# Two attention layers of a graph network: four mask buffers by head, one exponential, a cut last strip

## The edit

Four mask buffers instead of three, of 3126 columns instead of 3200. A head now takes 26 units of the buffers: 25 tiles and one, `room`, in which DVE puts the head's sums; so `sums` and `src_part` go, DVE's wait for the store goes, and ACT waits for the store at tile 3, whose buffer held the last head's sums. The last target tile is 54 columns wide, and PE does one matmul with zeros a head for the rest of its PSUM rows. POOL has five parts of five tiles. The exponentials of the terms are made in place.

The table and the sums lie by head in DRAM: one head's slice is 128 pieces of 1700 bytes; a strip of all eight heads is 1024 pieces of 340 bytes instead of 128 of 2720. For the second attention's one head the pieces stay.

The second attention gets a phase `scaled_sums`. A target's common factor cancels in the division, so e can be max(near, exp(far + row)), with `near` an exponential per source and `row` made in `target_shares`: one exponential on ACT, one max-and-multiply on DVE, the same matmuls, and no end of a strip at which the engines meet. The old `store_rows` and `gat_sums` stay behind it for the wide path.

In the closing layers the last strip is 565 columns (512 and 53).

```diff
@@ -73,11 +73,11 @@
-MASKS = 3
+MASKS = 4
...
-V_PARTS = ((0, 7), (7, 13), (13, 19), (19, 25))
+V_PARTS = tuple((lo, lo + PERIOD) for lo in range(0, TILES, PERIOD))
@@ aggregate_strip @@
+    live = min(SW, N_NODES - i * SW)
...
-                for lo, hi in halves(SW):
+                for lo, hi in halves(live):
@@ gat_linear @@
-                    sp.dma_start(g.table[:, i * STRIP:(i + 1) * STRIP, :],
-                                 tab[:, i % 2].rearrange("p t h c -> p t (h c)")).then_inc(stored[i % 2], 16)
+                    sp.dma_start(g.table[:, :, i * STRIP:(i + 1) * STRIP, :].rearrange("h p t c -> p h (t c)"),
+                                 tab[:, i % 2].rearrange("p h t c -> p h (t c)")).then_inc(stored[i % 2], 16)
@@ target_shares @@
+                if g.n == 2:
+                    link(ins)
+                    link(dve.tensor_scalar(g.att[:, 1, :], g.att[:, 1, :], k.top[:, 0:1], 0.0, ALU.add, ALU.max))
+                    dve.tensor_scalar(g.att[:, 1, :], g.att[:, 1, :], SLOPE - 1.0, None, ALU.mult)
@@ new @@
+def scaled_sums(nc, k, g):
+    w1 = D + 1
+    per_bank = BANK // w1
+    SLOTS = STRIP
...
+        tab = m.sb("tab", [P, TILES, w1], F32)
+        row = m.sb("row", [P, NP], F32)
+        e = m.sb("e", [P, SLOTS, SW], F32)
+        near, far = m.sb("near", [P, TILES], F32), m.sb("far", [P, TILES], F32)
+        sums = m.sb("sums", [P, 2, STRIP, w1], F32)
+        acc = m.ps("acc", [P, 2, 2 * BANK])
...
+        def each_step(eng, fn, j, between=None):
+            for s in range(SLOTS):
+                fn(j * TILES + s, s, s)
+            if between:
+                between()
+            with eng.Fori(0, TILES // SLOTS - 1) as u:
+                for slot in range(SLOTS):
+                    fn(u * SLOTS + (j * TILES + SLOTS + slot), u * SLOTS + (SLOTS + slot), slot)
+        with nc.Block() as block:
+            @block.sync
+            def _(sp):
+                def load_row(i):
+                    sp.dma_start(row[:, i * SW:(i + 1) * SW], g.scale_row[0, i * SW:(i + 1) * SW]
+                                 .partition_broadcast(P)).then_inc(row_in[i], 16)
+                def load_tab(i):
+                    at = slice(i * STRIP, (i + 1) * STRIP)
+                    sp.dma_start(tab[:, at, :], g.table[0, :, at, :]).then_inc(tab_in[i], 16)
+                load_row(0)
+                for i in range(STRIPS):
+                    load_tab(i)
+                for i in range(1, STRIPS):
+                    load_row(i)
+                for j in range(STRIPS):
+                    sp.wait_ge(acc_out, j + 1)
+                    sp.dma_start(g.sums[0, :, j * STRIP:(j + 1) * STRIP, :], sums[:, j % 2]).then_inc(stored[j % 2], 16)
...
+            @block.scalar
+            def _(act):
+                nc.scalar.activation(near[:, :], g.att[:, 0, :], ACT.Exp, bias=k.top[:, 2:3]).then_inc(near_ready, 1)
+                act.wait_ge(far_ready, 1)
+                for j in range(STRIPS):
+                    act.wait_ge(row_in[j], 16)
+                    def step(n, s, slot):
+                        act.wait_ge(steps_done, n + 1)
+                        act.nop(nofuse=True)
+                        nc.scalar.activation(e[:, slot, :], row[:, j * SW:(j + 1) * SW], ACT.Exp,
+                                             bias=far[:, bass.ds(s, 1)]).then_inc(exps, 1)
+                    each_step(act, step, j)
+            @block.vector
+            def _(dve):
+                dve.tensor_scalar(far[:, :], g.att[:, 4, :], k.top[:, 3:4], None, ALU.add).then_inc(far_ready, 1)
+                dve.wait_ge(near_ready, 1)
+                def finish(j):
+                    dve.wait_ge(steps_done, SLOTS + (j + 1) * TILES)
+                    if j > 1:
+                        dve.wait_ge(stored[j % 2], j // 2 * 16)
+                    for c in range(0, STRIP, per_bank):
+                        c1 = min(STRIP, c + per_bank)
+                        at = c // per_bank * BANK
+                        ins = dve.tensor_copy(sums[:, j % 2, c:c1, :], acc[:, j % 2, at:at + (c1 - c) * w1]
+                                              .rearrange("p (t c) -> p t c", c=w1))
+                    ins.then_inc(acc_out, 1)
+                for j in range(STRIPS):
+                    def step(n, s, slot):
+                        dve.wait_ge(exps, n + 1)
+                        dve.nop(nofuse=True)
+                        dve.scalar_tensor_tensor(
+                            out=e[:, slot, :], in0=e[:, slot, :], scalar=near[:, bass.ds(s, 1)],
+                            in1=one(k.C[:, :, j * SW:(j + 1) * SW], s),
+                            op0=ALU.max, op1=ALU.mult).then_inc(weights, 1)
+                    each_step(dve, step, j, (lambda: finish(j - 1)) if j else None)
+                finish(STRIPS - 1)
+            @block.tensor
+            def _(pe):
+                pe.sem_inc(steps_done, SLOTS)
+                for j in range(STRIPS):
+                    if j > 1:
+                        pe.wait_ge(acc_out, j - 1)
+                    def step(n, s, slot):
+                        if j == 0 and slot == 0:
+                            if isinstance(s, int):
+                                pe.wait_ge(tab_in[0], 16)
+                            else:
+                                for i in range(1, STRIPS):
+                                    pe.wait_ge(tab_in[i], 16)
+                        pe.wait_ge(weights, n + 1)
+                        for c in range(STRIP):
+                            ins = pe.matmul(acc_tile(j, c), e[:, slot, c * P:(c + 1) * P], one(tab, s),
+                                            start=isinstance(s, int) and s == 0 and c % per_bank == 0, stop=False,
+                                            skip_group_check=True)
+                        ins.then_inc(steps_done, 1)
+                    each_step(pe, step, j)
@@ branch_sums @@
-        mask = m.sb("mask", [P, MASKS, NP], BF16)
+        mask = m.sb("mask", [P, MASKS, LIVE], BF16)
...
-        src_part = m.sb("src_part", [P, 2, TILES * heads], F32)
-        sums = m.sb("sums", [P, TILES, 2, w1], F32)
+        low = m.sb("low", [P, TILES // PERIOD, heads], F32)
...
+        UNITS = TILES + 1
+        assert 2 * UNITS % MASKS == 0
+
         def slot(e, s):
-            return (e * TILES + s) % MASKS
...
+            return (e * UNITS + s) % MASKS
+
+        def freed(h, s):
+            before = s - MASKS if s >= MASKS else s - MASKS + 1
+            return h * TILES + (before + 1 + TILES)
+
+        def room(e, n):
+            flat_room = mask[:, slot(e, TILES), :].bitcast(F32)
...
-                        sp.dma_start(tab[:, :, :], g.table[:, :, bass.ds(h * w1, w1)]).then_inc(tab_in, 16)
+                        sp.dma_start(tab[:, :, :], g.table[bass.ds(h, 1)].rearrange("a p t c -> p (a t) c")
+                                     ).then_inc(tab_in, 16)
...
+                    def store(e, h):
                         sp.wait_ge(added, h + 1)
-                        sp.dma_start(g.sums[:, :, bass.ds(h * w1, w1)], sums[:, :, 0, :]).then_inc(stored, 16)
+                        sp.dma_start(g.sums[bass.ds(h, 1)].rearrange("a p t c -> p (a t) c"), room(e, 1)
+                                     ).then_inc(stored, 16)
...
-                            act.wait_ge(tiles_done, freed(e, h, s))
+                            if s == MASKS - 1:
+                                act.wait_ge(stored, h * 16 + 16)
+                            else:
+                                act.wait_ge(tiles_done, freed(h, s))
...
-                        dve.wait_ge(stored, h * 16 + 16)
+                        both, total = room(e, 0), room(e, 1)
...
+                            if s == 0:
+                                pe.matmul(block_of(e, LAST)[:, 0:half], k.zeros[:, 0:P],
+                                          v[:, 0, 0, :, :].rearrange("p r c -> p (r c)"), start=False, stop=False,
+                                          skip_group_check=True)
...
-                                    ins = pe.matmul(block_of(e, t), mask[:, slot(e, s), t * P:(t + 1) * P],
+                                    wide = cols(t, t + 1)
+                                    ins = pe.matmul(block_of(e, t)[0:wide.stop - wide.start], mask[:, slot(e, s), wide],
@@ gat_nodes @@
-                    sp.dma_start(sums[:, i % 2], g.sums[:, i * STRIP:(i + 1) * STRIP, :]).then_inc(sums_in[i % 2], 16)
+                    sp.dma_start(sums[:, i % 2].rearrange("p h t c -> p h (t c)"),
+                                 g.sums[:, :, i * STRIP:(i + 1) * STRIP, :].rearrange("h p t c -> p h (t c)")
+                                 ).then_inc(sums_in[i % 2], 16)
@@ attention_sums @@
-    g.table = nc.dram_tensor(f"table{n}", [P, TILES, D + heads], F32).ap()
-    g.sums = nc.dram_tensor(f"att_sums{n}", [P, TILES, D + heads], F32).ap()
+    g.table = nc.dram_tensor(f"table{n}", [heads, P, TILES, D // heads + 1], F32).ap()
```

(83 more changed lines are left out.)

51 lines of the change are left out of this document (24 added, 27 removed).

## The program it belongs to

```python
def gat_conv(x, src, dst, W, att_src, att_dst, bias, heads, out_c, concat):
    xh = (x @ W).reshape(N, heads, out_c)
    a_src = jnp.sum(xh * att_src, axis=-1)
    a_dst = jnp.sum(xh * att_dst, axis=-1)
    alpha = jax.nn.leaky_relu(a_src[src] + a_dst[dst], 0.2)
    m = jax.ops.segment_max(alpha, dst, num_segments=N)
    e = jnp.exp(alpha - m[dst])
    s = jax.ops.segment_sum(e, dst, num_segments=N)
    msg = xh[src] * (e / s[dst])[:, :, None]
    return jax.ops.segment_sum(msg, dst, num_segments=N)   # + bias
h = elu(gat_conv(x, s, d, W1, att_src1, att_dst1, b1, heads=8, out_c=16, concat=True))
out = gat_conv(h, s, d, W2, att_src2, att_dst2, b2, heads=1, out_c=128, concat=False)

def sage_conv(x, edge_attr, src, dst, W, b, ew, eb):       # five times, relu between
    agg = segment_sum(x[src] + edge_attr @ ew.T + eb, dst) + x + eb
    return (agg / deg[:, None]) @ W + b
```

## Where the time went without the edit

| What | us |
|---|---|
| median of three runs | 2518.39 |
| the profiled execution | 2503.54 |
| its span, first to last instruction | 2501.4 |
| first attention's sums, 962 to 1517 | 555 |
| second attention's shares and sums, 1610 to 1830 | 220 |
| closing layers, 1895 to the end | 606 |
| PE busy, of the span | 1876.9 (75%) |
| DVE busy | 1497.5 (60%) |
| ACT busy | 1100.2 (44%) |
| POOL busy | 851.1 (34%) |

### Its profile

The page is one execution under the profiler, slowest core; times in us unless marked ns, Lnnn a source line. Parts: engine busy times, 40 slices in busy tenths (PEclk is TensorE's granted clock), DMA queues, the critical chain, the costliest instruction groups (busy, mean ns, idle before and its releaser), DMA issues. The chain is left out here.

```text
span 2501.4 us, 63883 instructions
## 1 busy us (share of the span) xinstructions
PE 1876.9 (75%) x24587; PEld 1492.8 (60%) x24702; DVE 1497.5 (60%) x2352; ACT 1100.2 (44%) x1774; POOL 851.1 (34%) x613
## 2 busy tenths in 40 slices
PE   4799999539999634767777771288816999999996
PEld 2698999426666434667667671277814555555554
DVE  6898999165666535888888885399971110110113
ACT  1455555105554316888888881198910110110100
POOL 0999897035554505656655600000031000000000
PEclk8899999669999867999999996599968999999998
DMA  1100000121111111123213112301020000000001
GB/s 48 37 14 13 13 14 13 28 62 39 41 42 41 32 61 37 35 36 35 34 30 30 15 31 60 106 16 27 10 80 14 9 7 6 6 8 4 13 15 41
DMA packets 134984, 75.13 MB, mean 30 GB/s; under 512 B 65226, under 2 KB 122863, under 8 KB 134512
## 3 DMA queue, kind: packets, MB, share of 16 engines
q1 hardware_dynamic: 131415, 69.13, 12.0%
q0 software_dynamic: 3328, 2.56, 0.6%
HBM read 53.01 MB, written 18.66 MB: 29 GB/s over the span
## 5 line engine op out<-in xcount | busy, mean ns | idle before, releaser
L1946 ACT ACTIVATE branch_mask<-branch_row,att_att 128x3126 bf16<-128x3126 f32 (+1 forms) x208 | 467.5, 2293 | 82.8 <-PE branch_acc L2020 48.0
L2020 PE MATMUL branch_acc<-branch_v,branch_mask 128*128 128x102 bf16 x5000 | 274.2, 213 | 122.5 <-DVE branch_mask L1978 61.7
L427 POOL DMA_INDIRECT swp_slab<-records,e_rows x100 | 331.7, 3317 | 90.3 <-POOLq L108 55.6
L1978 DVE TENSOR_TENSOR branch_mask<-branch_mask,k_C 128x3126 bf16<-128x3126 bf16 (+1 forms) x208 | 303.8, 1491 | 68.8 <-ACT branch_mask L1946 68.3
L2020 PEld LDWEIGHTS branch_acc<-branch_v,branch_mask 128*128 128x128 bf16 x5000 | 243.7, 100 | 139.0 <-DVE branch_mask L1978 73.3
L2278 DVE SCALAR_TENSOR_TENSOR sage_y<-sage_pO,k_rdeg,sage_b 128x128 f32<-128x128 f32 x125 | 34.6, 344 | 470.7 <-PE sage_pO L2203 470.4
L859 PE MATMUL sage_pA<-k_C,k_x_parts 128*128 x2175 | 304.9, 297 | 4.7 <-issue 0.8
L859 PEld LDWEIGHTS sage_pA<-k_C,k_x_parts 128*128 x2250 | 173.1, 98 | 132.1 <-issue 1.6
L2259 ACT ACTIVATE sage_aggT<-sage_pA 128x640 f32<-128x640 f32 x25 | 17.6, 703 | 496.0 <-PE sage_pO L2203 392.6
L351 PE MATMUL swp_pw<-swp_key_hot,swp_low_hot 128*128 128x100 bf16 x1568 | 199.5, 216 | 30.1 <-DVE swp_key_hot L345 30.1
L859 PE MATMUL sage_pA<-k_C,sage_parts 128*128 x1460 | 203.4, 297 | 2.2
(11 more groups left out here) (297 smaller groups left out, 3190.6 us busy)
## 6 DMA issues: line engine op xcount, KB each, us to landing
branch_row<-dst_row SPq DMA_DIRECT2D x24, 384.0 KB
mean_feat<-in_edge_attr SPq DMA_DIRECT2D x100, 72.0 KB, 1.9
branch_row<-dst_row SPq DMA_DIRECT2D x8, 411.0 KB, 6.4
sum_shares<-dst_rows SPq DMA_DIRECT2D x10, 320.0 KB, 5.6
sage_edges<-edgeT SPq DMA_DIRECT2D x25, 122.5 KB
table<-lin_tab SPq DMA_DIRECT2D x5, 340.0 KB, 2.5
branch_tab<-table SPq DMA_DIRECT2D x8, 212.5 KB
att_sums<-branch_sums SPq DMA_DIRECT2D x8, 212.5 KB
```

What stands on the lines that cost most here:

```text
L427: pool.indirect_dma_start(slab[:, t % 2, j * ROW:(j + 1) * ROW, :].rearrange("p e f -> p (e f)"), None, k.records, bass.IndirectOffsetOnAx ...
L1946: nc.scalar.activation(mask[:, slot(e, s), cols(lo, hi)], row[:, cols(lo, hi)], ACT.Relu, bias=g.att[:, 1, bass.ds(h + s * heads, 1)], sca ...
L1978: dve.tensor_tensor(at[:, cols(lo, hi)], at[:, cols(lo, hi)], k.C[:, s, cols(lo, hi)], ALU.min).then_inc(masked, 1)
L2020: ins = pe.matmul(block_of(e, t), mask[:, slot(e, s), t * P:(t + 1) * P], v[:, s, 0:2, :, :].rearrange("p x r c -> p (x r c)"), start=Fals ...
```

## Forecast, written ahead of the run

Bounds: a buffer ring (first attention), DVE with ACT and PE close behind (second), PE (closing layers). -43.4 + 1.2 - 55.1 - 10.7 = -108.0 took the profiled 2503.5 to 2395.5, or 2410 as a median; range 2390 to 2440.

## Measured

Faster: a run takes 4.5% less time than it did.

The changed kernel takes 2403.6 us (median of 4 runs, 2402.6 to 2409.2) against 2517.7 for the kernel before (4 runs, 2512.6 to 2521.1): a ratio of 0.955, with a 95% interval from 0.953 to 0.958. A second comparison gave 2403.9 against 2511.7, 0.956 (0.955 to 0.958). The forecast was 2410, in a range of 2390 to 2440.

A forecast was written before the change was run, and what follows sets the result against it.

The forecast's parts named there:

- First attention: First attention: a fourth buffer opens the 12.46 us ring of ACT waiting for PE to free the direct tile's buffer; -43.4 us.
- Period 11.4: First attention, five tiles from direct to direct: 12.46 us falls to 11.4, floor ACT's 11.16; -5.0 us a head.
- end -4.0: End of the first attention: the 6.1 us wait for 3200 pieces of 68 bytes becomes about 2.1 with 128 pieces.
- The store wait at tile 3: Head's end, first attention: ACT waits for the sums' store, mostly covered by tile 1; +0.3 us a head, +3.9 if uncovered.
- Rival 1: First attention gives its gain back at the head's end, by a late store or DVE losing to POOL; +27, 2437; chance 0.15.
- Rival 4: First attention: mask buffers 6252 bytes apart, off multiples of 64, slow DVE's mask op; +182, about 2593; chance 0.05.
- Second attention: Second attention: PE becomes the bound at 1.116 us a step, stream 143.3 us, PE starting at 1620.8 instead of 1628.57; -55.1.
- The skipped phases: Behind the second attention: two more phases of the wide-range path are stepped over, 3.45 us each; +6.9.
- Layout by head: First table's stores and first sums' loads in 340-byte pieces: +1.2 us a transfer, only the nodes' first load uncovered; +1.2.
- Closing layers: Closing layers, PE the path: 375 matmuls of the last strips go from 128 to 53 columns, 0.0286 us each; -10.7.
- From the profile to the median: Whole kernel: the runs' median, 2518.4, lies 0.6% above the profiled execution, so 2395.5 becomes 2410 for a median.
- the sum's -108.0: Whole kernel: first attention -43.4, layout +1.2, second attention -55.1 and closing layers -10.7 together, from the profiled 2503.5.

## Afterwards

### Why the prediction was right, and where it was not

*First attention: right, with its mechanism.* Predicted -43.4; the stage gave -43.1 between the two first profiles and -45 on the means. Period 11.4 predicted, 11.3 measured (45.2 us for four, mean of the eight heads), cycle 64.1 against 64.06, end -4.0 against -4.0. The store wait at tile 3 was named, put at 0.3 us a head and was to stay under 1 us. It did not: ACT waits 9.7 us in five of the seven heads, and 1.2 to 1.9 a head over the profiles. The part of a head's cycle outside its four periods grew by 0.9 (18.0 to 18.9). That the cycle came out to a tenth is partly luck, since the periods gave 5.5 us a head instead of 5.0. Rival 1 (gain given back) did not come, though DVE is nearly as full as ACT: it waits 15.8 us for ACT in the whole stage.

*Rival 4 (the buffers' places): it did not come.* Buffers 6400 or 6272 bytes apart all have the same offset from a multiple of 64, buffers 6252 apart have four different ones. The operation took 1885 to 1900 ns in the four profiles with 6400, 1908 to 1923 in the seven with 6252, and 1916 with 6272. So the places don't make the difference of some 25 ns either. The Trainium skill (VectorE: DVE Perf Modes, Mode 2×_1P) asks for an alignment of 4 bytes only, and the trace agrees: 6252 is a multiple of 4, and 1916 against 1921 ns is no penalty.

*Second attention: right.* Predicted -55.1; the stage gave -57.0 between the two first profiles. PE's step 1.116 against 1.12, stream 143.3 against 141.6, start 7.8 us earlier against 7.5. The skipped phases were mis-sized: 6.9 against 8.2, because the 3.45 a phase held only the gap and not the 1.5 us that the next stage's first load loses.

*Layout by head: the step that failed.* The text had the five table stores hidden beside DVE's work and priced them at 1.2 us each if they were not; the one on the path was to be the nodes' first load, +1.2. It is the other way round. The reads cost nothing (nodes' stage 32.6 to 32.4 on the means), and stores stand ahead of PE, of ACT and of the stage's end for +5. Two terms failed: the price, 1.37 ns a piece worked out from 68-byte pieces, where the 340-byte ones took (6.3 - 2.5)/896 = 4.2 ns each (2.8 with the 5.0 us of the shortest profile); and the cover, for which the text looked at DVE alone and not at the load of x behind each store on SP. The Trainium skill (DMA: Bandwidth & Descriptors, Specifications) says that transfers under 512 bytes are done by read-modify-write. By it the text gave a far dearer piece. The trace shows such a price for stores and nothing of it for loads, 3.7 us against 3.5.

*Closing layers: right, a little short.* 0.0286 us a matmul predicted, 0.031 measured, -11.5 against -10.7. The stage itself shows -9.8 in the first pair of profiles because of the clock (below).

*From the profile to the median: a term that did not hold.* The sum gave 2395.5 for the profiled execution, and 14.5 us were added because the median lay that far above it. The profiled execution after, 2402.6, is at its own median. The kernel before's profile was shorter than usual and its median of three longer: the three later comparisons gave it medians of 2510.8 to 2511.7 (7 to 11 runs), and from there the sum's -108.0 gives about 2403. So the +14.5 came from two chance values. That 2410 lies only 6 us above the result is partly luck: the +14.5 also made up for what the sum lacked, the +5 of the stores and what came in stages nobody touched. The second linear stage is one of these, +1.8 on the means. It takes 47.4 to 48.2 us in the eight profiles with the first attention's part and 45.3 to 46.8 in the four without, so that part brings it; how it does stays open.

### What to carry to other kernels

A ring of buffers costs what its slowest turn costs: one more buffer was worth 47 us here, until the engines' own work (four tiles of ACT) took over, and that floor could be read from the rows before. When a layout is changed for one reader, look at what is queued behind its writer too, and price writing in small pieces apart from reading them. Phases that an input steps over are not free: 3 to 4 us each here, and a kernel that steps over many of them should count them.

### What the runs showed of the hardware

A write of 340 KB in 340-byte pieces took 5.0 to 6.3 us in seven profiles, in 2720-byte pieces 2.5; reading the same bytes took 3.7 to 4.0 and 3.4 to 3.5.

At each change of layer in the closing stage PE stands idle for some 1.7 us until DVE and ACT have made its next input, and in some executions the granted clock then falls from 1.00 (2.4 GHz) to 0.50 (1.2 GHz) for some 3 us. The first of these windows is of the kernel after, the second of the one without the skipped phases, at the same change of layer:

```profile
2266.00:2268.00 2.00, 2.00 (x12) 1.73 (x11) 1.20 (x2) 0.74 (x1) 0.00 (x0) 0.50 0.00 0
```

```profile
2258.00:2260.00 2.00, 1.95 (x17) 1.17 (x17) 1.16 (x3) 0.74 (x1) 0.00 (x0) 1.00 0.00 0
```

It costs 1.6 us each time (27.6 instead of 26.0 for a layer's first strip). It came at none, one or two of the four changes: once in the kernel before's first profile, twice in the changed kernel's first, not at all in five others. That, and the first strip of all (21.5 to 22.7 us), is why the stage is 592.4 to 595.6 us long with the same code.

POOL's operations in the first attention were busy for 382 to 393 us (280 operations) in the seven profiles in which the four buffers are used, where the same elements took 300 to 316 (224 operations) in the four with the first attention as before. DVE's mask operation took 1909 to 1923 ns instead of 1885 to 1900. With the changed code made to wait three tiles back they took 363 us and 1908 ns. So the larger part of POOL's rise and about half of DVE's are there without the closer packing, and the rest came with it. Whether the first share is due to POOL's fifth part, no run tells.
